# Second layer of a graph network: four tiles of each edge group go to a dense one-hot sum in float32r with two parts, four to the scatter-add

## The diff under test

Every group now gives four tiles to the dense sum and four to the scatter-add. The dense sum has float32r operands: the message is split in two parts (`halves`), not three. The node number is split as 16 rows by 782 columns; a matmul takes eight rows of 16 features as its stationary operand and 392 columns as its moving one, so a tile has 2 parts x 2 row halves x 2 column halves. VectorE makes one column one-hot of a group, ScalarE three. The scatter-adds use four tables instead of five, and the epilogue turns the sums in 14 pieces instead of 13.

```diff
-WIDES = (3, 4)
-WIDE = max(WIDES)
+WIDE = 4
+ACT_TILES = 3
-TP = T - min(WIDES)
+TP = T - WIDE
-HI = P // D
+HR = P // D
+HI = 2 * HR
...
-        self.LC = math.ceil(math.ceil(n / HI) / 4)
+        self.LC = 2 * math.ceil(math.ceil(n / HI) / 4)
...
+    halves = [sb(f"halves{s}", [P, WIDE, D, 2], f32r) for s in range(2)]
...
-    hot_col = [sb(f"hot_col{s}", [P, WIDE, 4, S.LC], bf16) for s in range(2)]
-    placed = [sb(f"placed{s}", [P, WIDE, HI * D, 3], bf16) for s in range(2)]
+    hot_col = [sb(f"hot_col{s}", [P, WIDE, 2, S.LC], f32r) for s in range(2)]
+    placed = [sb(f"placed{s}", [P, WIDE, HI, D, 2], f32r) for s in range(2)]
...
+                def half_low(g, s):
+                    v.wait_ge(q["half_hi"], g + 1)
+                    need(v, q["place_ready"], g - 1)
+                    v.tensor_tensor(halves[s][:, :, :, 1], msg[s][:, TP:, :],
+                                    halves[s][:, :, :, 0].bitcast(f32), ALU.subtract).then_inc(q["half_lo"], 1)
...
                 def columns(g, s):
                     need(v, q["wide_done"], g - 1)
-                    for w in range(WIDE - WIDES[s], WIDE - 1):
+                    for w in range(WIDE - ACT_TILES):
...
+                    v.tensor_tensor(
+                        placed[s][:, :, :, :, :].rearrange("p w r f a -> p w r (f a)"),
+                        mask_r[:, :, :].unsqueeze(3).broadcast_to([P, WIDE, HI, 2 * D]),
+                        halves[s][:, :, :, :].bitcast(f32).rearrange("p w f a -> p w (f a)").unsqueeze(2)
+                        .broadcast_to([P, WIDE, HI, 2 * D]), ALU.mult).then_inc(q["place_ready"], 1)
...
+                def half_high(g, s):
+                    a.wait_ge(q["silu_ready"], g + 1)
+                    need(a, q["place_ready"], g - 1)
+                    a.activation(halves[s][:, :, :, 0], msg[s][:, TP:, :], ACT.Copy).then_inc(q["half_hi"], 1)
...
+                    for n in range(ACT_TILES):
+                        last = a.activation(square[:, n, :], iota_col[:, :], ACT.Square,
+                                            bias=minus_col[:, bass.ds(g, 1), WIDE - ACT_TILES + n])
+                    last.then_inc(q["squared"], 1)
...
+                    a.activation(hot_col[s][:, WIDE - ACT_TILES:, :, :].rearrange("p w a b -> p (w a b)"),
+                                 square[:, :, :].rearrange("p w b -> p (w b)"), ACT.Relu,
+                                 bias=k.ones[:, 0:1], scale=-1.0).then_inc(q["col_ready_act"], 1)
...
                 def body(g, s, use):
                     silu(g, s)
                     hi(g, s)
+                    half_high(g, s)
+                    squares(g)
                     mid(g, s)
...
-                    for w in range(WIDE - WIDES[s], WIDE):
-                        for part in range(3):
-                            for a in range(4):
...
+                    for w in range(WIDE):
+                        for part in range(2):
+                            for r in range(2):
+                                for a in range(2):
+                                    last = pe.matmul(
+                                        ps_wide[:, 2 * r + a, 0:S.LC],
+                                        placed[s][:, w, r * HR:(r + 1) * HR, :, part].rearrange("p r f -> p (r f)"),
+                                        hot_col[s][:, w, a, :],
...
```

More of the change, by code:

```diff
@@ L31 @@
 W = 2
-WIDES = (3, 4)
-WIDE = max(WIDES)
+WIDE = 4
+ACT_TILES = 3
 RING = 4
 AHEAD = 3
-TP = T - min(WIDES)
+TP = T - WIDE
 TABLES = TP + 1
-HI = P // D
+HR = P // D
+HI = 2 * HR
 LN_EPS = 1e-5
 BN_EPS = 1e-5
-f32, bf16 = mybir.dt.float32, mybir.dt.bfloat16
+f32, bf16, f32r = mybir.dt.float32, mybir.dt.bfloat16, mybir.dt.float32r
 i32, i16 = mybir.dt.int32, mybir.dt.int16
@@ L1067, in layer1 @@
     msg = [sb(f"msg1_{s}", [P, T, D], f32) for s in range(2)]
-    msg_res = sb("msg1_res", [P, T, D], f32)
+    msg_res = sb("msg1_res", [P, TP, D], f32)
     NP = 3 * D + 1
-    parts = [sb(f"parts1_{s}", [P, T, 3 * (D + 1)], bf16) for s in range(2)]
+    parts = [sb(f"parts1_{s}", [P, TP, 3 * (D + 1)], bf16) for s in range(2)]
+    halves = [sb(f"halves{s}", [P, WIDE, D, 2], f32r) for s in range(2)]
     def part_of(s, a):
@@ L1081, in layer1 @@
     ps_s = [ps(f"ps_s1{s}", [P, T, 64]) for s in range(2)]
-    iota_col = sb("iota_col", [P, 4 * S.LC], i16)
+    iota_col = sb("iota_col", [P, 2 * S.LC], i16)
     src_i = sb("src_int", [P, G, WIDE], i32)
@@ L1086, in layer1 @@
     minus_col = sb("minus_col", [P, G, WIDE], f32)
-    square = sb("square", [P, 4 * S.LC], bf16)
+    square = sb("square", [P, ACT_TILES, 2 * S.LC], bf16)
     src_r = sb("src_r", [P, G, WIDE], f32)
-    mask_r = sb("mask_r", [P, WIDE, HI], bf16)
-    hot_col = [sb(f"hot_col{s}", [P, WIDE, 4, S.LC], bf16) for s in range(2)]
-    placed = [sb(f"placed{s}", [P, WIDE, HI * D, 3], bf16) for s in range(2)]
+    mask_r = sb("mask_r", [P, WIDE, HI], f32)
+    hot_col = [sb(f"hot_col{s}", [P, WIDE, 2, S.LC], f32r) for s in range(2)]
+    placed = [sb(f"placed{s}", [P, WIDE, HI, D, 2], f32r) for s in range(2)]
     acc = sb("acc_wide", [P, 4, S.LC], f32)
@@ L1096, in layer1 @@
              "summed total_ready rowf_ready row_ready scatters_begun "
-             "mask_ready col_ready squared col_ready_act place_ready wide_done acc_added").split()
+             "half_hi half_lo mask_ready col_ready squared col_ready_act place_ready wide_done acc_added").split()
     q = {n: sem(n) for n in names}
-    def own(s):
-        return T - WIDES[s]
     in_sems = {n: [sem(f"{n}{s}") for s in range(2)] for n in ("e8_in", "drow_in", "srow_in", "win_in")}
@@ L1110, in _ @@
         def _(pool):
-            pool.iota(iota_col[:, :], pattern=[[1, 4 * S.LC]], base=0, channel_multiplier=0).then_inc(iota_set, 1)
+            pool.iota(iota_col[:, :], pattern=[[1, 2 * S.LC]], base=0, channel_multiplier=0).then_inc(iota_set, 1)
             pool.wait_ge(iota_set, 1)
@@ L1118, in _ @@
             v.tensor_scalar(gap[:, :, :], k.src[:, :, 0:TP], k.trash[:, 0:1], None, ALU.subtract)
-            link(v.tensor_copy(src_i[:, :, :], k.src[:, :, T - WIDE:]))
+            link(v.tensor_copy(src_i[:, :, :], k.src[:, :, TP:]))
             link(v.tensor_scalar(src_i[:, :, :], src_i[:, :, :], int(math.log2(HI)), None,
@@ L1124, in _ @@
             v.tensor_scalar_mul(minus_col[:, :, :], src_col[:, :, :], -1.0)
-            link(v.scalar_tensor_tensor(src_r[:, :, :], src_col[:, :, :], float(-HI), k.src[:, :, T - WIDE:],
+            link(v.scalar_tensor_tensor(src_r[:, :, :], src_col[:, :, :], float(-HI), k.src[:, :, TP:],
                                         ALU.mult, ALU.add))
             for s in range(2):
-                v.tensor_copy(parts[s][:, :, 3 * D:NP], k.weight[:, :].unsqueeze(1).broadcast_to([P, T, 1])
+                v.tensor_copy(parts[s][:, :, 3 * D:NP], k.weight[:, :].unsqueeze(1).broadcast_to([P, TP, 1])
                               ).then_inc(weights_set, 1)
@@ L1154, in load @@
                                  ).then_inc(in_sems["drow_in"][s], 16)
-                    sp.dma_start(src_row[s][:, 0:own(s), :].rearrange("p t f -> p (t f)"),
-                                 k.src_rows[bass.ds(g, 1), 0:own(s) * P].broadcast_to([P, own(s) * P])
+                    sp.dma_start(src_row[s][:, 0:TP, :].rearrange("p t f -> p (t f)"),
+                                 k.src_rows[bass.ds(g, 1), 0:TP * P].broadcast_to([P, TP * P])
                                  ).then_inc(in_sems["srow_in"][s], 16)
@@ L1176, in same_source @@
                     need(v, q["summed"], g - 1)
-                    for t in range(own(s)):
+                    for t in range(TP):
                         last = v.tensor_scalar(same[s][:, t, :], src_row[s][:, t, :],
@@ L1204, in residue @@
                     need(v, q["n_lo"], g)
-                    v.tensor_tensor(msg_res[:, :, :], msg[s][:, :, :], part_of(s, 0),
+                    v.tensor_tensor(msg_res[:, :, :], msg[s][:, 0:TP, :], part_of(s, 0),
                                     ALU.subtract).then_inc(q["n_res"], 1)
+                def half_low(g, s):
[3 more added lines that the diff above has]
+                                    halves[s][:, :, :, 0].bitcast(f32), ALU.subtract).then_inc(q["half_lo"], 1)
                 def low(g, s):
@@ L1223, in place @@
                     need(v, q["wide_done"], g - 1)
[L1224 to L1228, removed]
+                    v.wait_ge(q["half_lo"], g + 1)
+                    v.tensor_tensor(mask_r[:, :, :], k.iota[:, 0:HI].unsqueeze(1).broadcast_to([P, WIDE, HI]),
+                                    src_r[:, bass.ds(g, 1), :].rearrange("p g w -> p (g w)")
+                                    .unsqueeze(2).broadcast_to([P, WIDE, HI]), ALU.is_equal
                                     ).then_inc(q["mask_ready"], 1)
                     v.wait_ge(q["mask_ready"], g + 1)
[L1231 to L1235, removed]
+                    v.tensor_tensor(
```

(81 more changed lines are left out.)

## The computation

```python
x_j = node_features[col]                                        # col = dst
m = jnp.einsum('ei,ej,ijh->eh', x_j, edge_attr, W_msg_tp) * norm_msg_tp
m = jax.nn.silu(m)
m = m @ W_msg_lin * norm_lin
agg = jax.ops.segment_sum(m, row, num_segments=n_nodes)         # row = src, unsorted
u = jnp.einsum('ni,nh,ihk->nk', node_features, agg, W_upd_tp) * norm_upd_tp
return node_features + jax.nn.silu(u) @ W_upd_lin * norm_lin
```

## Where the time went without the edit

| What | Before |
|---|---|
| Time, median of 3 (lowest to highest) | 8158.98 us (8158.81 to 8160.19) |
| The profiled execution's own time | 8160.37 us |
| Its span | 8158.6 us |
| Window 4600 to 7900 us, second layer: PE busy | 3300.00 us |
| same window: DVE busy | 2747.10 us |
| same window: ACT busy | 1658.40 us |
| same window: POOL busy | 2781.64 us |
| same window: granted TensorE clock | 1.00 |

### Its profile

How to read it: one execution, slowest core, us unless ns; L and a number is a source line. 1 busy time by engine, 2 the same in 40 slices (tenths; PEclk the granted TensorE clock), 3 DMA queues, 4 the chain that set the end, 5 groups by cost and what they waited for, 6 DMA issues and landing times. The chain is left out here.

```text
span 8158.6 us, 196472 instructions
## 1 busy us (share of the span) xinstructions
PE 7334.1 (90%) x56770; PEld 5431.9 (67%) x56770; DVE 6490.9 (80%) x16516; ACT 3781.2 (46%) x7023; POOL 6071.0 (74%) x5074
## 2 busy tenths in 40 slices
PE   1888988898988898988885999999999999999993
PEld 0677777777777777777773666666666666666661
DVE  2788888888888888888878888888888888888874
ACT  1444444444444444444443445445445445455440
POOL 0677777777777777777772888888888888888880
PEclk9999999999999999999997999999999999999997
DMA  1111111111111111111113444444445555544442
GB/s 30 27 20 20 19 20 19 20 19 20 19 19 20 20 19 19 20 20 20 19 37 85 67 66 66 67 66 66 67 66 66 66 66 66 67 65 66 67 55 40
DMA packets 729991, 343.74 MB, mean 42 GB/s; under 512 B 451538, under 2 KB 673885, under 8 KB 729963
## 3 DMA queue, kind: packets, MB, share of 16 engines
q0 software_dynamic: 365216, 68.17, 14.6%
q1 hardware_dynamic: 364490, 275.12, 13.0%
q10 hardware_dynamic: 256, 0.13, 0.0%
HBM read 308.10 MB, written 34.81 MB: 42 GB/s over the span
## 5 line engine op out<-in xcount | busy, mean ns | idle before, releaser
L667 POOL DMA_INDIRECT xg<-gather_rows,idx x3232 | 3083.7, 954 | 1097.1 <-issue 981.8
L1402 POOL DMA_INDIRECT sums<-total,row x1818 | 2977.5, 1638 | 595.0 <-issue 550.4
L777 PE MATMUL ps_w<-W2s,hT 128*128 128x256 f32 x12928 | 2976.0, 383 | 42.1 <-DVE prod L841 41.4
L1375 PE MATMUL ps_wide<-hot_col,placed 128*128 128x391 bf16 x16968 | 2918.1, 330 | 0.0
L777 PEld LDWEIGHTS ps_w<-W2s,hT 128*128 128x128 f32 x12928 | 2431.4, 190 | 547.1 <-DVE prod L841 186.6
L1375 PEld LDWEIGHTS ps_wide<-hot_col,placed 128*128 128x128 bf16 x16968 | 1730.8, 103 | 1050.4 <-issue 1.3
L841 DVE TENSOR_TENSOR prod<-ps_w,xg 128x512 f32<-128x512 f32 x1616 | 1079.4, 689 | 529.2 <-DMA xg<-gather_rows,idx 333.5
L706 ACT ACTIVATE hT<-ps_h,b1c 128x512 f32<-128x512 f32 x1616 | 1016.7, 679 | 320.0 <-PE ps_h L765 319.1
L848 DVE TENSOR_REDUCE msg<-prod 128x32 f32<-128x512 f32 x1616 | 1058.0, 675 | 0.0
L1296 ACT ACTIVATE parts<-msg_res 128x128 bf16<-128x128 f32 x404 | 174.8, 433 | 1721.1 <-DVE msg_res L1205 1721.1
L872 DVE TENSOR_SCALAR hot<-iota,rel_t 128x256 bf16<-128x256 bf16 x3232 | 771.7, 315 | 112.9 <-DVE ea_res L824 112.2
(11 more groups left out here) (184 smaller groups left out, 5416.6 us busy)
## 6 DMA issues: line engine op xcount, KB each, us to landing
dst_row<-dst_rows SPq DMA_DIRECT2D x404, 256.0 KB
xg<-gather_rows,idx POOLq DMA_INDIRECT x3232, 2.4
q_win<-q_rows SPq DMA_DIRECT2D x404, 96.0 KB
src_row<-src_rows SPq DMA_DIRECT2D x202, 160.0 KB
sums<-total,row POOLq DMA_INDIRECT x1818, 3.0
ea<-in_edge_attr SPq DMA_DIRECT2D x404, 64.0 KB
src_row<-src_rows SPq DMA_DIRECT2D x202, 128.0 KB
e<-in_edge_attr SPq DMA_DIRECT2D x404, 32.0 KB
```

Source lines behind the costliest of these rows:

```text
L667: pool.indirect_dma_start(xg[r][:, t, :], None, k.rows, bass.IndirectOffsetOnAxis(ap=idx[r][:, t:t + 1], axis=0)).then_inc(xg_in[r][t], 16)
L777: last = pe.matmul(bank[:, w, :, :].rearrange("p i o -> p (i o)"), hT[half][:, j, col:col + P], k.W2[:, j, :], start=(j == 0), stop=(j == 1))
L1375: last = pe.matmul(ps_wide[:, a, 0:S.LC], placed[s][:, w, :, part], hot_col[s][:, w, a, :], start=first, stop=isinstance(g, int) and g == ...
L1402: pool.indirect_dma_start(k.sums[t], bass.IndirectOffsetOnAxis(ap=row[s][:, t:t + 1], axis=0), total[s][:, t, :], None, compute_op=ALU.add ...
```

## Measured

The edit saved 2.9% of the run time.

| What | Before | After |
|---|---|---|
| Time, median (lowest to highest) | 8159.34 us (8158.81 to 8160.19) | 7919.9 us (7916.5 to 7923.58) |
| Ratio to before, 95% interval | | 0.9706 (0.9692 to 0.9721) |
| Span of the profiled execution | 8158.6 us | 7919.4 us |
| One group of the second layer, (first to last scatter-add) / 404 | 8.74 us | 8.16 us |

The kernel is 239 us faster, a clear gain, but 160 us short of the forecast of 7760 us and just outside its range. The first layer did not move. From the last scatter-add to the end it is 7.5 us shorter (189.2 instead of 196.7 us), with one table less to add up; all the rest lies in the beat of a group.

What follows compares the result with a forecast made beforehand. GpSimd's scatter-adds were to set the pace, just ahead of the others: two groups fall from 17.48 to 15.54 us, 1.94 us a pair times 202 is 392 us, plus some 5 us for one table less, giving 7760 us, range 7660 to 7900.

Steps and rivals of the forecast that it cites:

- 0.190 us if the weight load shows: TensorE, second layer: if float32r weights load like float32 ones and this shows, 12.2 + 3.0 = 15.2 us for two groups.
- The danger that it named: TensorE's dense matmuls: float32r needs more than one pass, 0.352 us each, a pair 25.5 us, kernel near 9790 us; slower: 0.13.
- that branch: TensorE with float32r weight loads showing at 0.190 us: 64 matmuls and the rest take 15.2 us for two groups.
- eight scatter-adds "at the same 1.94 us each": GpSimd, second layer: eight scatter-adds in two groups instead of nine, 15.5 us, so GpSimd sets the end.
- scatter-adds that are not held up at all: GpSimd, second layer: scatter-adds at 1.86 us throughout would give 14.9 us for two groups and 7640 us.
- VectorE was put at 14.4 us: VectorE, two groups: 14.5 us busy before; larger placed tile about 1.5 us more, one-hot work about 1.6 us less.
- ScalarE was put at 6.7 us a group: ScalarE, second layer: grows to about 6.7 us a group, still under 7.7.
- the growth of "nearly 2 us": ScalarE, second layer: its work was to grow by nearly 2 us a group.
- stalls between engines this evenly loaded: Second layer's edge loop: such stalls would push the time up; no size given.
- The table less: Scatter-add tables: one less to zero and add brings some 5 us more.

## Looking back

### Why the prediction was right in kind and 160 us too low

**Main cause of the gain: one scatter-add less in two groups, on the engine that sets the pace.** GpSimd issues the scatter-adds of the second layer without a pause before and after the change. Two groups had nine, at 1.94 us from one to the next, 17.48 us; now they have eight, 16.3 us. With a third of TensorE's dense work taken out of the kernel before, it took 8213 us and not less than 8159; with one scatter-add of four taken out of the changed kernel it took 7653 instead of 7920 us. Both show GpSimd as the limit. TensorE was full as well before (no idle time ahead of its dense matmuls), so the gain needed a shorter dense sum too. The prediction had this right.

**What the float32r form does: it makes room.** With four tiles to each side but the old bf16 sum in three parts, the kernel took 8540.6 us, 4.6% more than before, since TensorE then had 96 matmuls in two groups. With two float32r parts in place of three bf16 ones it has 64, at 0.188 us each. The room comes from the smaller count; each matmul is slower than the bf16 one of 0.172 us. The prediction gave 0.172 us, or 0.190 us if the weight load shows; the second is what came, and the weight load of 0.196 us beside it suggests why, though no run separated the two. The danger that it named, a float32r matmul of more than one pass at 0.352 us, did not come: 0.188 us for 392 columns. With one scatter-add of four left out, TensorE ran a group in 7.50 us without a gap, 15.0 us for two, against the 15.2 us forecast on that branch.

**The step that failed: eight scatter-adds "at the same 1.94 us each".** They came at 8.16 / 4 = 2.04 us. The 0.10 us more, times 4 x 404 scatter-adds, is about 160 us, the whole miss. The prediction allowed for scatter-adds that are not held up at all (1.86 us, 7640 us), and for none that are held up longer.

Taken alone a scatter-add is 1.55 us plus 0.30 us of issue; the rest is a hold, which the prediction took over as a constant from the trace before, when it belongs to the VectorE instruction that runs as the scatter-add begins. In the changed kernel every long scatter-add began while VectorE ran the step that multiplies the mask by the message parts, and ended 1.42 to 1.45 us after that step ended, 121 times of 121 in one stretch. That step had 1152 or 1536 elements and 1.36 or 1.76 us; it has 2048 and 2.29 us now. In the kernel before, half of the long ones were held by it, and half by a column one-hot of 0.6 us in two-byte types. The hold per group went from 0.37 to 0.73 us (the mean duration less 1.554 us, times 4.5 and times 4).

With the same step cut into four instructions, the changed kernel took 7694.5 us instead of 7919.9, and the mean scatter-add fell from 1.736 to 1.599 us, although VectorE had more to do; in the profiled executions all scatter-adds together took 229 us less, and the kernel 228 us less. With the step whole, and the one-hot steps that follow it written as two-operand compares, the long scatter-add was as long as before, 2.29 us as against 2.25. So the length of that one instruction is what kept back the expected gain.

The Trainium skill, page "SBUF — State Buffer", section "Who interferes with whom", says that a VectorE instruction with two SBUF inputs contends with a GpSimd instruction that reads SBUF, and its section "Summary: rules for kernel authors" says that the second of the two to issue blocks until the first has finished. The traces agree for the scatter-add: the step has two SBUF inputs, the scatter-add that begins inside it ends 1.43 us after the step's end, and one that begins just ahead of it (0.03 us in the kernel with four pieces) takes its 1.55 us. They show no hold the other way: in the changed kernel the step took 2.29 to 2.34 us in every group, whether a scatter-add had begun before it or not.

That the second SBUF input is what counts in this step is likely, and not isolated by a run. The VectorE step that multiplies the gathered products by the edge attributes also has two inputs, but one of them lies in PSUM: in the kernel with the two-operand compares, 398 of the 410 scatter-adds that began inside it, with 0.3 us or more of it to go, took at most 1.60 us, where a hold to 1.43 us after its end would have made them 1.76 us or more. A run that moves one input of the step that holds, and changes nothing else, was not made. And a second SBUF tensor is not the only thing that holds: the column one-hots of the kernel before, with one tensor operand in two-byte types, did so too.

**The other engines.** VectorE was put at 14.4 us for two groups and has 2271.28 of 2600 us, 14.3 us. ScalarE was put at 6.7 us a group and has 1875.57 of 2600 us, 5.9 us; it had 4.4 us before (1658.40 of 3300 us at 8.74 us a group), and the growth of "nearly 2 us" would have given 6.4, so the 6.7 did not follow from it. Neither sets the pace; VectorE even waits 0.9 us a group for ScalarE, which waits for a scatter-add to land. The prediction named "stalls between engines this evenly loaded" as what could push the time up. That is right in direction alone: GpSimd waited for no engine between its scatter-adds, and the loss is a hold inside them, in none of the lists of waits.

**The table less.** 5 us were forecast; the stretch after the last scatter-add is 7.5 us shorter.

### What to carry to other kernels

When an engine is full, look at the spread of its instructions' durations before multiplying the mean: 1.55 us three times and 2.3 us once is a price and a hold, and a change can alter the hold without touching the instruction. Where scatter-adds on GpSimd set the pace, as here, look for the longest single VectorE instruction that they begin in; here it mattered more than VectorE's total. Four short ones in its place cost VectorE 0.3 us a group here (2.55 us instead of 2.29) and made the group 0.56 us shorter (225 us over 404). And a cheaper form on one engine pays through what it lets be taken from another: judge the two together. Here a dense sum shorter by a third with nine scatter-adds in two groups took 8213 us, and eight scatter-adds with the long dense sum took 8541 us; neither beat the kernel before.

### What was not expected of the hardware

- The hold does not show as waiting. It is in the scatter-add's recorded duration (1.55 to 3.65 us), while its row lists only the 0.30 us of issue.
- It depends on where the loop settles. With the low part left out of the changed kernel's dense sum, and so half of TensorE's dense work, the kernel ran a spell of 400 us with 179 scatter-adds instead of 197. Two of them that began 0.07 us and 0.96 us after the start of the step that multiplies the mask by the message parts took 3.65 and 2.76 us. The profiled execution took 7965 us, 45 us more than the changed kernel, with less work for TensorE. TensorE's granted clock in that spell was 0.85 instead of 1.00; which of the two moved the loop is not shown.
- A compare with one tensor operand in two-byte types holds them too. In the kernel before, half of the long scatter-adds began 0.10 to 0.14 us after the first of two column one-hots had begun, and took 1.91 to 1.95 us. They ended 1.43 us after that first one ended, though the next followed without a gap: the hold ends with one instruction and not with the series.
- Two steps do not hold them: the multiplication with one input in PSUM, and the reduction with one input. In the kernel before, 357 scatter-adds began inside the reduction with 0.3 us or more of it to go, and each took 1.55 to 1.58 us.
- A float32r matmul of 392 columns takes 0.188 us here, a bf16 one of 391 takes 0.172 us, and each float32 record of 256 columns 0.230 us.
